# Attention scores and row maxima in two halves of two heads, with the scores issued earlier

## The chip, the cores and the metric

The kernel runs on one core of a Trainium2 chip. The metric is the device time of one execution in microseconds (us).

## The reference

The input is four sequences of 512 rows of 512 values, and for each sequence a context of 512 rows of 256.

```python
x = x + tanh(g_xattn) * selective_scan(ctx, layernorm(x))   # state-space scan, 16 states
h = rms(layernorm(x), w_ln1)                                # then a transformer layer
q, k, v = h @ wq + bq, h @ wk + bk, h @ wv + bv             # 16 heads of 32
q, k = rope(q, k)
scores = einsum('bqhd,bkhd->bhqk', q, k) * 32 ** -0.5
scores = where(causal, scores, finfo.min)
attn = softmax(scores)
x = x + einsum('bhqk,bkhd->bqhd', attn, v) @ wo             # then router, 8 experts, shared expert
```

The change concerns the line of the scores and the row maximum inside the softmax.

## The kernel before

The work runs in five rounds, numbered here -1 to 3, and an expert stage after them. Round r does the attention of sequence r and, beside it, the scan of sequence r + 1. So round -1 has only a scan, rounds 0 to 2 have both ("mixed rounds"), and round 3 has only attention. Every engine has its own instruction stream in a fixed order; semaphores alone order them against each other.

The attention of a sequence is cut into 16 quads (NQ), numbered q: block i = q // 4 of 128 query rows, and the four heads 4m to 4m + 3 with m = q % 4. A score row of a quad has W = 128 (i + 1) columns (the mask is causal), so quads 0 to 3 have 128 columns for each head, and quads 12 to 15 have 512. Four PSUM banks (SB, called "scores" in the profile) hold the scores of one quad, one bank a head. There is one such set.

For each quad, these steps follow one another:

- TensorE, `scores` (L647, L650): for the four heads a product of queries and keys (two matmul records each), then for the four heads a matmul that adds the mask. It first waits until all four exponentials of the quad before are done, as they read the same banks.
- VectorE, `row_max` (L1424): one reduction over all four banks gives the negated row maxima nm.
- ScalarE, `probs` (L1037): four exponentials EX, one a head, each with its row sum. The sum is read by a second record, ACTIVATION_READ_ACCUMULATOR.
- TensorE, `turn` (L660): each head's EX is transposed into one PSUM bank (PB; in round 3 two banks alternate).
- ScalarE, `keep_turned` (L1045): a copy to PT. The copies and the exponentials of the next quad alternate on ScalarE: copy 0, copy 1, exponential 0, exponential 1, copy 2, exponential 2, copy 3, exponential 3.
- TensorE, `weigh` (L671, L675): product with the values, after all four copies. Then `context` (L1434, L1056, L1825) normalises it, and every fourth quad `finish` makes the output product, the residual and the router's logits of the block before, in steps that are spread over the next quads. One is a product of 12 matmuls (L528) in quads 4, 8 and 12, another one of 12 narrow matmuls for the router in quads 7 and 11.

The scan of the other sequence is laced through the same streams. It has 64 pieces, four a quad. ScalarE writes a decay (L1002) into the one bank HT1 after the scan before it has read it; VectorE runs the scan (L1372); TensorE transposes the states (`turn_states`, L592) into the one bank HT0; VectorE adds them to YA (`add_state`, L1382). GpSimd makes the scan's other input (L1782). On VectorE a quad of a mixed round reads: scan 0, context, row_max of the next quad, add, scan 1, add, scan 2, add, finish, scan 3, add, invert (the reciprocal of the row sums, L1429). On TensorE it reads: scores of the next quad, then four times turn and turn_states, with finish among them, then weigh.

Of the kernel before, what the change touches and what calls it, by code (L numbers as in the profile page):

```python
# [29 lines left out]
UN = T4 * NH  # L30
HG = 4
NQ = UN // HG

MASKED = -3.0e38


def at(e, what, n):

    if n > 0:
        e.wait_ge(what, n)  # L40


def build(nc, x_in, ctx_in, gates_in, w_in_in, chan_in, xproj_in, dtproj_in, watt_in, bqk_in,
# [4 lines left out]
    ALU, ACT, AX = mybir.AluOpType, mybir.ActivationFunctionType, mybir.AxisListType  # L48
# [3 lines left out]
    with ctx:  # L52
        def sem(name):
            return ctx.enter_context(nc.semaphore(name))
# [92 lines left out]
        nm = mid("nm", [P, HG])  # L147
# [72 lines left out]
        SB = pb("scores", [P, HG, L])  # L220
# [33 lines left out]
        s_mm, mx_done, ex_done = sem("scores_ready"), sem("row_max"), sem("exp_ready")  # L254
# [268 lines left out]
        def _(pe):  # L523
# [111 lines left out]
                    pe.wait_ge(rope_s, 8 * b + m - 1)  # L635
                nc.tensor.matmul(A[m % 2][:], perm[:], QB[:, m % 2, :], start=True, stop=True).then_inc(rot_mm, 1)

            def scores(b, q):
                i, m = quad(q)
                W = P * (i + 1)  # L640
                if q == 0:
                    pe.wait_ge(v_done, T4 * b + T4)
                    pe.wait_ge(qk_done, 8 * b + 8)
                at(pe, ex_done, UN * b + HG * q)
                for a in range(HG):
                    r = HD * a
                    nc.tensor.matmul(SB[:, a, 0:W], QK[r:r + HD, m, i * P:(i + 1) * P], QK[r:r + HD, 4 + m, 0:W],  # L647
                                     start=True, stop=False)
                for a in range(HG):
                    mm = nc.tensor.matmul(SB[:, a, W - P:W], identb[:], maskb[:], start=False, stop=True)  # L650
                mm.then_inc(s_mm, 1)

# [46 lines left out]
            def round_(b, s):  # L699
                att, scn = b >= 0, s < B  # L700
                if b > 0:
                    finish(b - 1, T4 - 1, 0)
                if scn:
                    inproj(s, 0)
                    inproj(s, 1)
                if att:
                    for tt in range(T4):
                        turn_rows(b, tt)
                if scn:
                    inproj(s, 2)  # L710
                if b > 0:
                    finish(b - 1, T4 - 1, 1)
                if scn:
                    inproj(s, 3)
                if att:
                    values(b, 0)
                    values(b, 1)
                if b > 0:
                    finish(b - 1, T4 - 1, 2)
                if att:  # L720
                    values(b, 2)
                    values(b, 3)
                if scn:
                    xdbl(s)
                for m in range(8):
                    if att:
                        product(b, m)
                        if m:
                            rotate(b, m - 1)
                    if scn:  # L730
                        if m < 2:
                            du_term(s, 2 * m)
                            du_term(s, 2 * m + 1)
                        if m == 2:
                            turn_c(s)
                        if 2 <= m < 6:
                            delta(s, m - 2)
                if att:
                    rotate(b, 7)
                    scores(b, 0)  # L740
                for q in range(NQ):
                    i, m = quad(q)
                    if att and q + 1 < NQ:
                        scores(b, q + 1)
                    for a in range(HG):
                        if att:
                            turn(b, HG * q + a)
                        if scn and q:
                            turn_states(s, T4 * (q - 1) + a)
                        if att and i and (m, a) in ((0, 1), (2, 1), (3, 2)):  # L750
                            finish(b, i - 1, (0, 0, 1, 2)[m])
                    if att:
                        weigh(b, q)
                if scn:
                    for q in range(NB - T4, NB):
                        turn_states(s, q)
                    for tt in range(T4):
                        turn_z(s, tt)
# [163 lines left out]
        def _(act):  # L922
# [109 lines left out]
            def probs(b, v):  # L1032
                q, a = divmod(v, HG)
                W = P * (quad(q)[0] + 1)
                act.wait_ge(mx_done, NQ * b + q + 1)
                at(act, t_mm, UN * b + v - HG + 1)
                nc.scalar.activation(EX[:, a, 0:W], SB[:, a, 0:W], ACT.Exp, bias=nm[:, a:a + 1],  # L1037
                                     accum_out=rs[:, q % 2, a:a + 1]).then_inc(ex_done, 1)
# [272 lines left out]
        def _(dve):  # L1311
# [106 lines left out]
                nc.vector.scalar_tensor_tensor(QK[:, m, :], RC[:, m % 2, :], f, RS[:, m % 2, :],  # L1418
                                               ALU.mult, ALU.add).then_inc(qk_done, 1)

            def row_max(b, q):
                W = P * (quad(q)[0] + 1)
                dve.wait_ge(s_mm, NQ * b + q + 1)
                nc.vector.tensor_reduce(nm[:], SB[:, :, 0:W], AX.X, ALU.max, negate=True).then_inc(mx_done, 1)  # L1424

            def invert(b, q):
                dve.wait_ge(ex_done, UN * b + HG * (q + 1))
                at(dve, rw_done, NQ * b + q - 1)
                nc.vector.reciprocal(ri[:, q % 2], rs[:, q % 2]).then_inc(ri_done, 1)  # L1429
# [26 lines left out]
            def round_(b, s):  # L1456
                att, scn = b >= 0, s < B
                if att:
                    row_stats(b)
                if scn:  # L1460
                    conv(s, 0)
                if b > 0:
                    finish(b - 1, T4 - 1, 1)
                if scn:
                    conv(s, 1)
                if att:
                    for k in range(KC):
                        h1_rest(b, k)
                if scn:
                    silu_u(s, 0)  # L1470
                    silu_u(s, 1)
                    conv(s, 2)
                if b > 0:
                    finish(b - 1, T4 - 1, 2)
                if scn:
                    conv(s, 3)
                    silu_u(s, 2)
                    silu_u(s, 3)
                if b > 0:
                    finish(b - 1, T4 - 1, 3)  # L1480
                if att:
                    for tt in range(T4):
                        values(b, tt)
                if scn:
                    z_stats(s)
                    for rt in range(T4):
                        z_gate(s, rt)
                for m in range(8):
                    if att:
                        rope_out(b, m)  # L1490
                    if scn and 2 <= m < 6:
                        delta_relu(s, m - 2)
                if scn:
                    for et in range(T4):
                        delta_sum(s, et)
                        delta_u(s, et)
                if att:
                    row_max(b, 0)
                    invert(b, 0)
                for q in range(NQ):  # L1500
                    i, m = quad(q)
                    k = T4 * q
                    more = att and q + 1 < NQ
                    if scn:
                        scan(s, k)
                    if att and q:
                        context(b, q - 1)
                    if more:
                        row_max(b, q + 1)
                    if scn and q:  # L1510
                        add_state(s, k - 4)
                    if scn:
                        scan(s, k + 1)
                    if scn and q:
                        add_state(s, k - 3)
                    if scn:
                        scan(s, k + 2)
                    if scn and q:
                        add_state(s, k - 2)
                    if att and i and m != 1:  # L1520
                        finish(b, i - 1, (1, 0, 2, 3)[m])
                    if scn:
                        scan(s, k + 3)
                    if scn and q:
                        add_state(s, k - 1)
                    if more:
                        invert(b, q + 1)
                    if s == B and q == 11:
                        low_gate_up(0)
                        low_down(0)  # L1530
                if att:
                    context(b, NQ - 1)
                if scn:
                    for q in range(NB - T4, NB):
                        add_state(s, q)
                    scan_out(s)
# [526 lines left out]
```

## Time and profile before

| what | value |
|---|---|
| median of 3 runs | 1935.56 us (1935.07 to 1938.2) |
| profiled execution | 1934.3 us, of which span 1932.5 us |
| TensorE matmul busy | 1549.7 us (80%) |
| VectorE busy | 1179.2 us (61%) |
| ScalarE busy | 887.3 us (46%) |
| GpSimd busy | 810.2 us (42%) |
| mean granted TensorE clock | 0.850 |

The span is from the first to the last instruction. A share of busy time is a mean over all stages. The loops over quads run from about 276 to 445, 545 to 714, 813 to 981 and 1063 to 1182 us of the span; what stands between them are projections and the beginning of a scan, and from about 1203 us the expert stage follows. In the text a quad's times are those of the round that begins at 545 us, unless round 3 is named.

### The profile page before, as it was taken

How to read it: one execution, taken by the hardware profiler on the slowest of the kernel's cores; microseconds unless marked ns; L12 is line 12 of the kernel's file. 1: busy time of each engine (PE TensorE's matmuls, PEld its weight loads, DVE VectorE, ACT ScalarE, POOL GpSimd, SP SyncE). 2: the span in 40 equal slices, each digit the busy share in tenths (PEclk: the TensorE clock that was granted, in tenths of full speed). 3: DMA queues.
4: the chain of work that ended last, by engine and by line, in shares of the span. 5: the costliest groups of instructions: out<-in, count | busy, mean ns of one | idle time of the engine just before them, and what ended most of it. 6: DMA issues, size and time to landing. Idle time of an engine off the chain costs nothing.

```text
span 1932.5 us, 26585 instructions
## 1 busy us (share of the span) xinstructions
PE 1549.7 (80%) x9104; PEld 1184.7 (61%) x9104; DVE 1179.2 (61%) x1730; ACT 887.3 (46%) x1973; POOL 810.2 (42%) x809
## 2 busy tenths in 40 slices
PE   5246877777967778777769776899999999999995
PEld 2234545555635556445546444778888799999974
DVE  4689658887588886589863332333232566656545
ACT  4433446664366663466641563121211466666510
POOL 0595146552255541365522121144321455555544
PEclk8555976888967898868889687999999999999997
DMA  5620000210101111011101102822120577777464
GB/s 197 231 77 22 23 11 29 61 45 28 39 22 50 55 34 39 6 34 46 46 25 60 64 30 72 320 84 86 55 71 1 191 249 259 247 250 260 156 233 157
DMA packets 92373, 191.54 MB, mean 99 GB/s; under 512 B 8704, under 2 KB 25600, under 8 KB 88912
## 3 DMA queue, kind: packets, MB, share of 16 engines
q1 hardware_dynamic: 87120, 173.07, 26.2%
q0 software_dynamic: 5120, 16.78, 2.6%
q8 instruction: 74, 1.21, 0.3%
q14 instruction: 59, 0.48, 0.1%
HBM read 136.21 MB, written 53.61 MB: 98 GB/s over the span
## 4 chain that ended last, share of the span: by engine, by line
PE 42%; DVE 5%; issue 5%; ACT 3%; POOL 3%; DMA 0%; DVEq 0%; ACTq 0%; SPq 0%; POOLq 0%
PE scores L528 21%; PE bank L528 12%; PE scores L647 2%; POOL yab L1933 2%; PE bank L675 1%; PE bank L592 1%; PE bank L660 1%; DVE YA L1382 1%; ACT EX L1037 1%; PE bank L825 1%; DVE HS L1372 1%; ACT PT L1045 1%; PE scores L650 1%; DVE nm L1424 1%; ACT bank L1002 1%
## 5 line engine op out<-in xcount | busy, mean ns | idle before, releaser
L1782 POOL TENSOR_TENSOR GB<-DU,BB 128x512 f32<-128x512 f32 x256 | 327.8, 1294 | 125.7 <-DVE HS L1372 67.6
L592 PE MATMUL bank<-ident,HS 128*128 128x128 f32 x896 | 185.1, 342 | 173.0 <-DVE YA L1382 118.2
L1372 DVE TENSOR_TENSOR_SCAN HS<-bank,GB 128x512 f32<-128x512 f32 x224 | 273.4, 1220 | 47.8 <-ACT bank L1002 23.9
L592 PEld LDWEIGHTS bank<-ident,HS 128*128 128x128 f32 x896 | 125.1, 172 | 222.5 <-DVE YA L1382 157.3
L1002 ACT ACTIVATE bank<-DL,aneg 128x512 f32<-128x512 f32 x224 | 154.9, 692 | 131.8 <-DVE HS L1372 130.5
L1382 DVE SCALAR_TENSOR_TENSOR YA<-bank,Ct,YA 128x512 f32<-128x512 f32 x224 | 164.6, 735 | 28.6 <-PE bank L592 26.3
L1045 ACT ACTIVATE PT<-bank 128x128 f32<-128x128 f32 (+3 forms) x256 | 110.5, 432 | 112.8 <-PE bank L660 111.5
L528 PE MATMUL scores<-xth,wgh 128*128 128x256 f32 x552 | 158.2, 287 | 2.4 <-DVE fa L1668 1.3
L528 PE MATMUL scores<-xth,wgl 128*128 128x256 f32 x552 | 156.3, 283 | 0.0
L528 PE MATMUL scores<-xtl,wgh 128*128 128x256 f32 x552 | 156.2, 283 | 0.0
L660 PE MATMUL bank<-ident,EX 128*128 128x128 f32 x640 | 129.7, 310 | 27.8 <-ACT PT L1045 26.0
L1037 ACT ACTIVATE EX<-scores,nm 128x128 f32<-128x128 f32 (+3 forms) x256 | 133.7, 524 | 27.2 <-DVE nm L1424 26.8
L1905 POOL TENSOR_TENSOR fal<-fa,fah 128x512 fp32r<-128x512 f32 x36 | 46.4, 1290 | 201.1 <-ACT fah L1213 200.9
L528 PE MATMUL scores<-hah,wgh 128*128 128x512 f32 x320 | 125.4, 392 | 1.1 <-DVE lg L1454 1.1
L528 PE MATMUL scores<-hal,wgh 128*128 128x512 f32 x320 | 125.1, 391 | 0.0
L528 PE MATMUL scores<-hah,wgl 128*128 128x512 f32 x320 | 125.1, 391 | 0.0
L1888 POOL TENSOR_TENSOR wgl<-wgr,wgh 128x768 fp32r<-128x768 f32 x54 | 110.6, 2050 | 30.6 <-ACT wgh L1184 30.6
L660 PEld LDWEIGHTS bank<-ident,EX 128*128 128x128 f32 x640 | 81.5, 159 | 52.4 <-issue 32.3
L1634 DVE SCALAR_TENSOR_TENSOR ft<-ft,scores 128x512 f32<-128x512 f32 x36 | 24.7, 687 | 144.6 <-ACT ft L1206 144.6
L1424 DVE TENSOR_REDUCE nm<-scores 128x4 f32<-128x512 f32 (+3 forms) x64 | 95.2, 1488 | 28.6 <-PE scores L650 28.4
L1206 ACT ACTIVATE ft<-scores 128x512 f32<-128x512 f32 x36 | 21.6, 599 | 190.4 <-PE scores L528 190.4
L528 PEld LDWEIGHTS scores<-xth,wgh 128*128 128x128 f32 x552 | 105.8, 192 | 3.9 <-DVE fa L1668 1.7
(243 smaller groups left out, 3823.7 us busy)
## 6 DMA issues: line engine op xcount, KB each, us to landing
wgr<-wffn_in SPq DMA_DIRECT2D x108, 384.0 KB, 6.4
wdr<-wffn_in SPq DMA_DIRECT2D x81, 256.0 KB, 3.1
BB<-b_scratch SPq DMA_DIRECT2D x64, 256.0 KB, 3.2
xg<-V SPq DMA_DIRECT2D x1, 11776.0 KB, 40.5
xr<-xg SPq DMA_DIRECT2D x23, 512.0 KB, 5.7
yg<-ysb SPq DMA_DIRECT2D x23, 512.0 KB, 6.4
hah<-hhd SPq DMA_DIRECT2D x5, 1024.0 KB, 6.0
hal<-hhd SPq DMA_DIRECT2D x5, 1024.0 KB, 8.1
```

What stands on the lines that cost most here:

```text
L528: mm = nc.tensor.matmul(out_, parts[a](k), rhs_parts[b](k), start=(k == 0 and j == 0), stop=(k == n - 1 and j == 2))
L592: mm = nc.tensor.transpose(state_bank(s, q)[:, et * P:(et + 1) * P], HS[:, n % 2, et, tt * P:(tt + 1) * P], ident[:])
L660: mm = nc.tensor.transpose(turned_bank(b, v)[:, kb * P:(kb + 1) * P], EX[:, a, kb * P:(kb + 1) * P], ident[:])
L1002: nc.scalar.activation(decay_bank(s, k), DL[:, et, :], ACT.Exp, scale=aneg[:, et, n:n + 1]).then_inc(dA_ready, 1)
L1037: nc.scalar.activation(EX[:, a, 0:W], SB[:, a, 0:W], ACT.Exp, bias=nm[:, a:a + 1], accum_out=rs[:, q % 2, a:a + 1]).then_inc(ex_done, 1)
L1045: nc.scalar.activation(PT[:, a, 0:W], turned_bank(b, v)[:, 0:W], ACT.Copy).then_inc(pt_done, 1)
L1372: nc.vector.tensor_tensor_scan(HS[:, n % 2, et, :], decay_bank(s, k), GB[:, k % 4, :], 0.0, ALU.mult, ALU.add).then_inc(scan_done, 1)
L1382: nc.vector.scalar_tensor_tensor(YA[:, tt, :], state_bank(s, q), Ct[:, tt, n:n + 1], YA[:, tt, :], ALU.mult, ALU.add).then_inc(y_acc, 1)
L1424: nc.vector.tensor_reduce(nm[:], SB[:, :, 0:W], AX.X, ALU.max, negate=True).then_inc(mx_done, 1)
L1782: nc.gpsimd.tensor_tensor(GB[:, k % 4, :], DU[:, et, :], BB[:, n % 2, :], ALU.mult).then_inc(gb_ready, 1)
L1888: nc.gpsimd.tensor_tensor(wgl[raw][:, c, :], wgr[raw][:, c * 2 * EW:(c + 1) * 2 * EW], wgh[raw][:, c, :].bitcast(f32), ALU.subtract).then_ ...
L1905: nc.gpsimd.tensor_tensor(fal[:, b % 2, c, :], fa[:, s % 2, :], fah[:, b % 2, c, :].bitcast(f32), ALU.subtract).then_inc(f_al, 1)
```

## The change

The scores of a quad are made in two halves p = 2q + h of two heads. The reduction goes over two banks, and writes two of nm's four columns. The semaphores s_mm and mx_done count halves (NP = 2 NQ a sequence). A half waits only for its own two exponentials of the quad before. The first half of a quad is now issued one quad earlier: on TensorE ahead of the last turn of quad q the first half of quad q + 2, and on VectorE the reduction of the same half ahead of the fourth scan. The second half stays where the whole was.

```diff
@@ TensorE
-            def scores(b, q):
+            def scores(b, p):
+                q, h = divmod(p, 2)
...
-                at(pe, ex_done, UN * b + HG * q)
-                for a in range(HG):
+                at(pe, ex_done, UN * b + HG * (q - 1) + 2 * h + 2)
+                for a in (2 * h, 2 * h + 1):
...
                     scores(b, 0)
+                    scores(b, 1)
+                    scores(b, 2)
                 for q in range(NQ):
                     if att and q + 1 < NQ:
-                        scores(b, q + 1)
+                        scores(b, 2 * q + 3)
                     for a in range(HG):
+                        if att and a == 3 and q + 2 < NQ:
+                            scores(b, 2 * q + 4)
                         if att:
                             turn(b, HG * q + a)
@@ ScalarE, probs
-                act.wait_ge(mx_done, NQ * b + q + 1)
+                act.wait_ge(mx_done, NP * b + 2 * q + a // 2 + 1)
@@ VectorE
-            def row_max(b, q):
+            def row_max(b, p):
+                q, h = divmod(p, 2)
...
-                nc.vector.tensor_reduce(nm[:], SB[:, :, 0:W], AX.X, ALU.max, negate=True).then_inc(mx_done, 1)
+                nc.vector.tensor_reduce(nm[:, 2 * h:2 * h + 2], SB[:, 2 * h:2 * h + 2, 0:W], AX.X, ALU.max, negate=True).then_inc(mx_done, 1)
...
                     row_max(b, 0)
+                    row_max(b, 1)
+                    row_max(b, 2)
                     invert(b, 0)
...
                     if more:
-                        row_max(b, q + 1)
+                        row_max(b, 2 * q + 3)
...
                     if att and i and m != 1:
                         finish(b, i - 1, (1, 0, 2, 3)[m])
+                    if att and q + 2 < NQ:
+                        row_max(b, 2 * q + 4)
                     if scn:
                         scan(s, k + 3)
```

## Rows read from the trace of the kernel before

**Rows 1.** Busy time by stretch: a mixed round's loop, round 3's loop, the expert stage

```profile
core 0: us, PE busy (x) PEld busy (x) DVE busy (x) ACT busy (x) POOL busy (x), PEclk, DMA share, GB/s
...
545.00:714.00 169.00, 125.18 (x939) 85.62 (x939) 144.66 (x178) 110.57 (x296) 98.59 (x105) 0.76 0.14 43
...
1063.00:1182.00 119.00, 85.05 (x731) 54.73 (x728) 40.56 (x63) 75.68 (x244) 24.93 (x46) 0.79 0.13 45
...
1240.00:1932.50 692.50, 651.32 (x3682) 571.87 (x3680) 333.42 (x548) 261.54 (x511) 305.33 (x250) 0.97 0.48 164
```

**Rows 2.** Page, part 5: exponentials and row maxima, busy, mean ns, idle before

```profile
L1037 ACT ACTIVATE EX<-scores,nm 128x128 f32<-128x128 f32 (+3 forms) x256 | 133.7, 524 | 27.2 <-DVE nm L1424 26.8
...
L1424 DVE TENSOR_REDUCE nm<-scores 128x4 f32<-128x512 f32 (+3 forms) x64 | 95.2, 1488 | 28.6 <-PE scores L650 28.4
```

**Rows 3.** VectorE's groups by form in 545 to 714 us

```profile
L1372 DVE TENSOR_TENSOR_SCAN HS<-bank,GB 128x512 f32<-128x512 f32 x62 | 75.6, 1220 | 8.6 <-ACT bank L1002 7.4
...
L1424 DVE TENSOR_REDUCE nm<-scores 128x4 f32<-128x2048 f32 x4 | 9.1, 2286 | 2.6 <-PE scores L650 2.6
L1424 DVE TENSOR_REDUCE nm<-scores 128x4 f32<-128x1536 f32 x4 | 7.0, 1755 | 2.0 <-PE scores L650 2.0
L1424 DVE TENSOR_REDUCE nm<-scores 128x4 f32<-128x1024 f32 x4 | 4.9, 1223 | 0.8 <-PE scores L650 0.7
...
L1424 DVE TENSOR_REDUCE nm<-scores 128x4 f32<-128x512 f32 x4 | 2.7, 685 | 0.0
```

**Rows 4.** Timeline, quad 5 of a mixed round: start us, length us

```profile
597.55 1.22 DVE L1372 TENSOR_TENSOR_SCAN HS<-bank,GB 128x512 f32<-128x512 f32 x1
...
598.87 1.22 DVE L1424 TENSOR_REDUCE nm<-scores 128x4 f32<-128x1024 f32 x1
...
600.00 0.74 DVE L1382 SCALAR_TENSOR_TENSOR YA<-bank,Ct,YA 128x512 f32<-128x512 f32 x1
...
600.66 1.21 DVE L1372 TENSOR_TENSOR_SCAN HS<-bank,GB 128x512 f32<-128x512 f32 x1
...
602.70 1.22 DVE L1372 TENSOR_TENSOR_SCAN HS<-bank,GB 128x512 f32<-128x512 f32 x1 [0.18 <-ACT bank L1002]
...
603.50 0.66 PE L660 MATMUL bank<-ident,EX 128*128 128x128 f32 x2
...
604.75 1.22 DVE L1372 TENSOR_TENSOR_SCAN HS<-bank,GB 128x512 f32<-128x512 f32 x1 [0.18 <-ACT bank L1002]
```

**Rows 5.** Timeline, scores and row maxima in quad 10

```profile
650.33 1.66 PE L647 MATMUL scores<-QK 32*128 32x384 f32 x8
...
652.57 1.76 DVE L1424 TENSOR_REDUCE nm<-scores 128x4 f32<-128x1536 f32 x1 [1.15 <-PE scores L650]
```

**Rows 6.** Timeline, first router matmul and the turn behind them, quad 11

```profile
668.24 0.36 PE L528 MATMUL bank<-rth,h2h 128*128 128x10 f32 x1
...
670.80 0.90 PE L660 MATMUL bank<-ident,EX 128*128 128x128 f32 x3
```

**Rows 7.** Timeline, the row maxima read in quads 12 and 14

```profile
676.81 2.29 DVE L1424 TENSOR_REDUCE nm<-scores 128x4 f32<-128x2048 f32 x1 [1.79 <-PE scores L650]
...
701.70 2.29 DVE L1424 TENSOR_REDUCE nm<-scores 128x4 f32<-128x2048 f32 x1 [0.80 <-PE scores L650]
```

**Rows 8.** Timeline, quad 13 of round 3

```profile
1159.02 1.14 PE L647 MATMUL scores<-QK 32*128 32x512 f32 x8
...
1160.32 1.04 PE L660 MATMUL bank<-ident,EX 128*128 128x128 f32 x8
...
1162.85 0.69 ACT L1037 ACTIVATE EX<-scores,nm 128x512 f32<-128x512 f32 x1 [0.60 <-DVE nm L1424]
...
1163.53 0.68 ACT L1037 ACTIVATE EX<-scores,nm 128x512 f32<-128x512 f32 x1
1164.10 0.20 ACT L1037 ACTIVATION_READ_ACCUMULATOR EX<-scores,nm 128x1 f32 x1
1164.19 0.59 ACT L1045 ACTIVATE PT<-bank 128x512 f32<-128x512 f32 x1
...
1165.33 0.61 ACT L1045 ACTIVATE PT<-bank 128x512 f32<-128x512 f32 x1
```

More of the change, by code:

```diff
@@ L32 @@
 NQ = UN // HG
+NP = 2 * NQ
 MASKED = -3.0e38
@@ L636, in rotate @@
                 nc.tensor.matmul(A[m % 2][:], perm[:], QB[:, m % 2, :], start=True, stop=True).then_inc(rot_mm, 1)
-            def scores(b, q):
+            def scores(b, p):
+                q, h = divmod(p, 2)
                 i, m = quad(q)
                 W = P * (i + 1)
-                if q == 0:
+                if p == 0:
                     pe.wait_ge(v_done, T4 * b + T4)
                     pe.wait_ge(qk_done, 8 * b + 8)
-                at(pe, ex_done, UN * b + HG * q)
-                for a in range(HG):
+                at(pe, ex_done, UN * b + HG * (q - 1) + 2 * h + 2)
+                for a in (2 * h, 2 * h + 1):
                     r = HD * a
@@ L648, in scores @@
                                      start=True, stop=False)
-                for a in range(HG):
+                for a in (2 * h, 2 * h + 1):
                     mm = nc.tensor.matmul(SB[:, a, W - P:W], identb[:], maskb[:], start=False, stop=True)
@@ L1419, in rope_out @@
                                                ALU.mult, ALU.add).then_inc(qk_done, 1)
-            def row_max(b, q):
+            def row_max(b, p):
+                q, h = divmod(p, 2)
                 W = P * (quad(q)[0] + 1)
-                dve.wait_ge(s_mm, NQ * b + q + 1)
-                nc.vector.tensor_reduce(nm[:], SB[:, :, 0:W], AX.X, ALU.max, negate=True).then_inc(mx_done, 1)
+                dve.wait_ge(s_mm, NP * b + p + 1)
+                nc.vector.tensor_reduce(nm[:, 2 * h:2 * h + 2], SB[:, 2 * h:2 * h + 2, 0:W], AX.X, ALU.max, negate=True).then_inc(mx_done, 1)
             def invert(b, q):
```

## The prediction, made before the changed kernel was run

> **What bounds the kernel now.** I read the busy times by stretch first. The change touches only the loops over quads: three mixed rounds like the one of 169 us, and round 3 of 119 us [rows 1]. The expert stage, 692.5 us at a granted clock of 0.97, is untouched. It starts when attention has ended, so what the loops lose or gain passes through to the end.
>
> In the mixed loop VectorE is busy 144.66 of 169 us [rows 1]. Its instructions also start one behind the other, so little room is left: it is the bound there, with short waits. The page says what those waits are: the row maxima wait 28.4 us for scores in all 64 quads, and ScalarE waits 26.8 us for the row maxima [rows 2]. Of VectorE's wait a mixed round has 5.3 us [rows 3], three of them about 16, so round 3 holds the rest, about 12.5 us. In round 3 VectorE is busy 40.56 us of 119 and ScalarE 75.68 [rows 1]: no engine is full, and the chain from one engine to the next sets the time. So the two kinds of rounds need two sums.
>
> The timeline of quad 5 shows the mixed round's beat. Scans start at 597.55, 600.66, 602.70 and 604.75 [rows 4], gaps of 3.11, 2.04 and 2.05. A decay is written only after the scan before it, so a gap can't be shorter than about 2.05. The first gap holds the reduction as well, and VectorE's own work sets it.
>
> **The cost of one reduction.** The four forms take 0.685, 1.223, 1.755 and 2.286 us for 512 to 2048 elements [rows 3]: 0.535 for each 512, with 0.15 that doesn't shrink. Halves should last 0.42, 0.69, 0.95 and 1.22. Back to back, VectorE starts the next instruction 0.08 before the one ahead ends (600.00 plus 0.74, next start 600.66 [rows 4]), so in the queue a half takes 0.34, 0.61, 0.87 and 1.14, and the second instruction costs only 0.07 net. Below nothing isn't possible; the upper bound is 0.15. Over the 64 that are added this is 4.5 to 9.6 us of VectorE's time, and only where it is the bound.
>
> The Trainium skill weighs against such splitting: "VectorE: DVE Perf Modes", the section on the TRN2 errata, gives every instruction a fixed cost, 120 cycles when it reads PSUM at 0.96 GHz, and advises tiles of 512 elements or more. By an estimate from that page 64 more instructions would cost 8 us, and the halves of the first four quads (256 elements) would be the poorest. The row's 0.15 agrees with the fixed cost, and its overlap of 0.08 takes back half.
>
> **A mixed round, first gap of each quad (what is removed).** The reduction there is now a half. Of the 15 in the loop three are narrow and four are of each other width, so 3 x 0.27 + 4 x 0.53 + 4 x 0.80 + 4 x 1.07 = 10.4 us go. The scores ahead of it are halved too. In quad 10 they begin at 650.33 and the reduction starts at 652.57 after a wait of 1.15 [rows 5]; with 0.8 less of products and 0.2 less of mask most of the wait goes. The longest, 1.79 in quad 12 [rows 7], leaves some 0.6. So 4.7 of the 5.3 us of waits go [rows 3]. Nothing else holds scan 1 back: its decay follows the first copy, which waits for the first turn, and that stands behind the same scores and comes earlier by the same amount. Together -15.1 us.
>
> **A mixed round, third gap (what is added).** Fourteen halves (two narrow, four of each other width) now stand ahead of the fourth scan: 2 x 0.34 + 4 x 0.61 + 4 x 0.87 + 4 x 1.14 = 11.2 us. VectorE has some slack there: scan and add take 1.14 + 0.66 = 1.80 of a gap of 2.05 (the idle 0.18 ahead of the scan at 604.75 [rows 4]). Eight of the gaps hold no finish step and give back 0.25 each, 2.0 us.
>
> Are their scores ready in time? In quad 5 the turn ahead of which they are put starts at 603.50, 0.80 after the scan at 602.70 [rows 4]. A half of the products and mask of that width takes about 1.0, so it is ready at 1.85, and VectorE arrives at 1.80: no wait. The two exponentials it waits for stand on ScalarE right behind the third decay and end before. Quads 7 and 11 are different: the router's matmuls are ahead of it on TensorE. In quad 11 they run from 668.24 to 670.80 [rows 6] and VectorE stands then anyway; the half scores come behind them, at the slow clock of that moment about 1.3 long: +1.2 there, +0.4 in quad 7, +0.2 in quad 13. Later in quad 11 ScalarE's lag covers 0.5 of it. Together +1.3.
>
> What is queued behind the new waits: on VectorE scan 3, its add and invert (ScalarE's next decay waits for the scan, GpSimd's widening for invert); on TensorE the last turn and turn_states, and behind them the fourth copy and weigh. The turn starts later by 0.8 to 1.3, but the fourth copy stands on ScalarE behind the fourth decay, which hides it except for 0.1 to 0.4; that lies beside the late scan, so I count it once, at nothing. If that cover were gone it would cost up to 0.4 in 14 quads, 5.6 a round.
>
> Quad 14 has no such half, so its saving is whole: 1.07 + 0.80 [rows 7]. At the loop's start scores and reduction of the third half delay scan 0 by 0.1 to 0.25, since VectorE waits there for all four exponentials anyway: +0.1.
>
> Sum of a mixed round: -15.1 + 11.2 - 2.0 + 1.3 + 0.1 = -4.5 us. Three: -13.5.
>
> **Round 3.** In quad 13 scores start at 1159.02, the first turn at 1160.32, the first exponential at 1162.85 after 0.60 of waiting for nm, the fourth copy at 1165.33 [rows 8]. Afterwards: first turn 0.6 earlier (half the scores); copies 0 and 1 earlier by as much; exponential 0 has its maximum from a quad ago and starts right behind copy 1, so the second exponential, whose row sum was read by 1164.30, is done about 1.25 earlier, at 1163.05. Then the new half of scores (0.77 at this fast clock) and the last turn (0.6) stand ahead of the fourth copy: 1164.45, against 1165.33, a gain of 0.9. Without the new half in the way it would have been more: TensorE had that turn done long before, and now it is late. For narrow quads the same sum gives about nothing, as the exponentials and copies are short against the inserted scores. I take 0.9 for the eight quads 7 to 14, 0.7 more for 14 (nothing is inserted there), 0.1 for the first seven: 8.6, and less 0.6 for quad 12, where VectorE's weight splits hold up the context: -8.0.
>
> **The sum.** -13.5 - 8.0 = -21.5 against the profiled 1934.3: 1912.8. The median of the runs is 1.3 above the profiled execution: 1914.
>
> **Rivals.**
> 1. *VectorE takes it back.* In the mixed rounds VectorE is full, and moving a reduction from one gap to another gives nothing there: the price is the same work plus 64 fixed parts. For it: 144.66 busy of 169 [rows 1]. Against it: the 5.3 us of waits are real idle time, and so are the 0.18s. If the halves wait as long for their scores in the third gap as the whole did in the first, the mixed rounds are at -1 to +1 each, and only round 3 gives: 1927.
> 2. *The inserted scores hold up the loop (slower).* The first half stands on TensorE ahead of the last turn and states, and of weigh, through single banks. If VectorE's new reduction waits x longer than reckoned in each of 42 mixed quads, and the later copy isn't hidden, the loss is 42x. At x = 0.5 the whole gain is gone. The granted clock speaks for it (0.76 in the mixed loop [rows 1]; at 1.2 GHz, half of full, a wide half of scores takes 1.3 to 1.5 us). Against it: in quad 5 the reckoned margin is -0.05. At x = 0.8 the sum is +12: 1947.
> 3. *More than reckoned.* The halves decouple enough that nearly all 28.4 us of waits go and the third gaps hide more: -32, about 1903.
> 4. *No change that can be measured:* gains of the two sums are eaten by a lower clock in the compressed loops, 1935.
>
> **How the numbers follow.** What a measurement of this kernel can tell from no change is about 0.2%, 3.9 us. Chances: forecast 0.52 (1906 to 1921), rival 1 0.20, rival 3 0.10, rival 4 0.06, rival 2 0.12. Faster takes the forecast, rival 3 and nearly all of rival 1: 0.81. Same: 0.08 (rival 4 and the edge of rival 1). Slower: 0.11. The unknown terms are the fixed part (0.07 or 0.15 each: 5 us), the cover of the fourth copy (to 17 us over three rounds) and round 3 (4 to 12). The range, 1900 to 1933, leaves out rival 2, rival 4 and the low tail.
>
> **What would show it.** The 128 reductions should last 0.42 to 1.22 us. In quads 5, 9 and 13 of a mixed round the first gap should be shorter by 0.5 to 1.1 and the third longer by 0.4 to 0.9. VectorE's wait for scores in a mixed round should fall from 5.3 to 2 to 3 us, most of it in quads 7 and 11. The mixed loop should last about 164.5 us and round 3's about 111. ScalarE's wait for nm should be nearly gone; in round 3 it should wait for the last turn instead. The prediction is wrong if the new reduction waits over half a microsecond in most quads, or if weigh moves back against the scans.

## The result, and the profile after

The changed kernel takes 1955.05 us (median of 4 runs, 1953.62 to 1955.65), the kernel before on the same chip 1935.32 (1933.48 to 1938.2). The ratio is 1.010, with a 95% interval of 1.0082 to 1.0117: 1% slower. The forecast was 1914 us, with a range of 1900 to 1933.

The busy times of the same stretches of the changed kernel (a mixed round's loop, round 3's loop) answer to [rows 1]:

```profile
core 0: us, PE busy (x) PEld busy (x) DVE busy (x) ACT busy (x) POOL busy (x), PEclk, DMA share, GB/s
...
549.50:720.00 170.50, 140.22 (x935) 93.30 (x935) 143.23 (x190) 109.03 (x294) 96.26 (x104) 0.74 0.13 41
...
1078.00:1206.50 128.50, 106.71 (x733) 64.99 (x731) 42.82 (x79) 75.74 (x244) 24.95 (x46) 0.72 0.12 41
```

VectorE and ScalarE do what they did. TensorE has as many instructions, but is busy 140 instead of 125 us in the mixed round and 107 instead of 85 in round 3. The groups of the whole run say on which instructions. First the products of scores before, then products and row maxima after (the latter answer to [rows 2]):

```profile
L647 PE MATMUL scores<-QK 32*128 32x256 f32 (+3 forms) x512 | 76.9, 684 | 29.8 <-ACT EX L1037 21.2 <-issue 6.4 <-DVE QK L1418 2.2
```

```profile
L650 PE MATMUL scores<-QK 32*128 32x256 f32 (+3 forms) x512 | 139.6, 633 | 34.0 <-ACT EX L1044 25.3 <-issue 6.4 <-DVE QK L1425 2.2
...
L1432 DVE TENSOR_REDUCE nm<-scores 128x2 f32<-128x256 f32 (+3 forms) x128 | 104.7, 820 | 66.9 <-PE scores L653 66.6
```

The same 512 records have nearly the same mean length (633 ns, before 684), but together they cover 139.6 us instead of 76.9. Before, they lay on top of one another; now fewer do. VectorE's wait for scores grows from 28.4 to 66.6 us. It should have fallen.

The timeline shows it at single groups. Quad 7 of a mixed round, and the scores issued after quad 12 in round 3:

```profile
626.71 1.22 DVE L1379 TENSOR_TENSOR_SCAN HS<-bank,GB 128x512 f32<-128x512 f32 x1 [0.18 <-ACT bank L1009]
...
627.35 0.36 PE L529 MATMUL bank<-rth,h2h 128*128 128x10 f32 x1
...
629.98 1.65 PE L650 MATMUL scores<-QK 32*128 32x384 f32 x4
...
632.00 0.96 DVE L1432 TENSOR_REDUCE nm<-scores 128x2 f32<-128x768 f32 x1 [1.74 <-PE scores L653]
...
632.87 1.21 DVE L1379 TENSOR_TENSOR_SCAN HS<-bank,GB 128x512 f32<-128x512 f32 x1
...
1183.53 1.13 PE L650 MATMUL scores<-QK 32*128 32x512 f32 x4
```

Two heads (x4, two records each) take 1.65 us where four took 1.66 [rows 5], and 1.13 where four took 1.14 [rows 8]. A half of the scores costs as much as the whole. In quad 7 it stands, with masks, behind the router's matmuls; VectorE waits, and the fourth scan starts 6.16 us after the third (626.71 to 632.87).

Where the time is, loop by loop (worked out from the starts of the 64 reciprocals L1429/L1437, one a quad, first to sixteenth of each round, in us):

| | round 0 | round 1 | round 2 | round 3 |
|---|---|---|---|---|
| before | 163.3 | 163.5 | 161.4 | 111.4 |
| after | 166.3 | 166.6 | 166.8 | 121.6 |

The loops lose 3.0, 3.1, 5.4 and 10.2, together 21.7; the spans differ by 21.4. So the loops account for the whole difference, and round 3 for half of it. (Outside them some 3 us are lost between the loops and 3.6 are gained behind the last reciprocal.)

### The profile page after: what moved, and what is told of

Read it like the earlier page. It is cut to its first block, busy times and chain, and to the rows that moved or that the text cites. A ratio compares the mean times of both kernels' runs of the same rounds, so it can differ in the third digit from the quotient of the medians.

```text
span 1953.9 us, 26649 instructions
## 1 busy us (share of the span) xinstructions
PE 1621.3 (83%) x9104; PEld 1221.2 (63%) x9104; DVE 1184.3 (61%) x1794; ACT 888.4 (45%) x1973; POOL 809.2 (41%) x809
## 4 chain that ended last, share of the span: by engine, by line
PE 42%; issue 5%; DVE 5%; POOL 3%; ACT 3%; DMA 0%; DVEq 0%; SPq 0%; ACTq 0%; POOLq 0%
PE scores L529 21%; PE bank L529 12%; PE scores L650 3%; POOL yab L1945 2%; PE bank L593 1%; PE bank L663 1%; DVE YA L1389 1%; DVE HS L1379 1%; PE bank L832 1%; PE bank L678 1%; ACT EX L1044 1%; ACT PT L1052 1%; PE scores L653 1%; DVE nm L1432 1%; POOL lal L1938 1%
## 5 line engine op out<-in xcount | busy, mean ns | idle before, releaser
L593 PE MATMUL bank<-ident,HS 128*128 128x128 f32 x896 | 196.8, 359 | 150.0 <-DVE YA L1389 94.8
L593 PEld LDWEIGHTS bank<-ident,HS 128*128 128x128 f32 x896 | 136.3, 182 | 196.6 <-DVE YA L1389 124.2
L1389 DVE SCALAR_TENSOR_TENSOR YA<-bank,Ct,YA 128x512 f32<-128x512 f32 x224 | 164.7, 735 | 33.1 <-PE bank L593 30.7
L650 PE MATMUL scores<-QK 32*128 32x256 f32 (+3 forms) x512 | 139.6, 633 | 34.0 <-ACT EX L1044 25.3
L663 PE MATMUL bank<-ident,EX 128*128 128x128 f32 x640 | 138.3, 326 | 13.7 <-ACT PT L1052 12.9
L1432 DVE TENSOR_REDUCE nm<-scores 128x2 f32<-128x256 f32 (+3 forms) x128 | 104.7, 820 | 66.9 <-PE scores L653 66.6
L1213 ACT ACTIVATE ft<-scores 128x512 f32<-128x512 f32 x36 | 21.5, 598 | 190.3 <-PE scores L529 190.3
```

The lines of the kernel that those rows point to most:

```text
L593: mm = nc.tensor.transpose(state_bank(s, q)[:, et * P:(et + 1) * P], HS[:, n % 2, et, tt * P:(tt + 1) * P], ident[:])
L663: mm = nc.tensor.transpose(turned_bank(b, v)[:, kb * P:(kb + 1) * P], EX[:, a, kb * P:(kb + 1) * P], ident[:])
L1389: nc.vector.scalar_tensor_tensor(YA[:, tt, :], state_bank(s, q), Ct[:, tt, n:n + 1], YA[:, tt, :], ALU.mult, ALU.add).then_inc(y_acc, 1)
L1432: nc.vector.tensor_reduce(nm[:, 2 * h:2 * h + 2], SB[:, 2 * h:2 * h + 2, 0:W], AX.X, ALU.max, negate=True).then_inc(mx_done, 1)
```

## The experiments

Three theories stood against each other at first. *Theory 1:* the price of a half is wrong, because the products of four heads run side by side and two heads take as long. *Theory 2:* the place of the early half, ahead of the last turn, holds the loop up (rival 2 of the prediction). *Theory 3:* the fixed cost of 64 more VectorE instructions.

**Two groups, nothing else.** The waits, the one reduction and the place stay as before:

```diff
-                for a in range(HG):
-                    nc.tensor.matmul(SB[:, a, 0:W], ..., start=True, stop=False)
-                for a in range(HG):
-                    mm = nc.tensor.matmul(SB[:, a, W - P:W], identb[:], maskb[:], start=False, stop=True)
+                for h in range(2):
+                    for a in (2 * h, 2 * h + 1):
...
+                        nc.tensor.matmul(SB[:, a, 0:W], ..., start=True, stop=False)
+                    for a in (2 * h, 2 * h + 1):
+                        mm = nc.tensor.matmul(SB[:, a, W - P:W], identb[:], maskb[:], start=False, stop=True)
```

> The kernel before, with one thing changed: TensorE issues the products of heads 0 and 1, their masks, then the products of heads 2 and 3, their masks, with nothing of another quad between. Waits, the one reduction and all places stay. Theory 1 (the four heads' products run side by side in the array, and two heads alone take as long as four): the products' busy time rises from 77 us to about 135 to 140, the first gap of most mixed quads gets longer, and the time rises by 25 to 50 us. Theory 2 (the place of the early half is what costs, a half costs half): the time stays within 4 us of before.

Measured: 1985.31 us against 1934.19, ratio 1.0254 (1.0234 to 1.0274), 51 us more, just above the 25 to 50 that I gave. The products are busy 139.5 us:

```profile
L648 PE MATMUL scores<-QK 32*128 32x256 f32 (+3 forms) x512 | 139.5, 632 | 27.6 <-ACT EX L1038 19.0 <-issue 6.4 <-DVE QK L1419 2.2
L1425 DVE TENSOR_REDUCE nm<-scores 128x4 f32<-128x512 f32 (+3 forms) x64 | 95.3, 1489 | 76.7 <-PE scores L651 76.7
```

This is the changed kernel's busy time, from an order of four groups of instructions alone. Theory 2 can't give it: nothing was moved to another place. What now stands between the two groups of products is the masks of heads 0 and 1.

**Four groups of one head.** As above, but product and mask of one head, then of the next.

```diff
                 for a in range(HG):
...
                     nc.tensor.matmul(SB[:, a, 0:W], ..., start=True, stop=False)
-                for a in range(HG):
                     mm = nc.tensor.matmul(SB[:, a, W - P:W], identb[:], maskb[:], start=False, stop=True)
```

> The kernel before, but TensorE issues the product and the mask of one head, then of the next: four groups of one head instead of one group of four. Waits and places stay. Theory 1 (products in different rows of the array run side by side only if no other matmul stands between, and a group takes the same time whatever its number of heads): products 77 us busy with one group and 139.5 with two come to 250 to 280 with four, the time to 2060 to 2110 us. Rival (the second group was late for another reason, the switch between product and mask): busy time grows by less than half of that, below 200 us.

Measured: 2152.60 us against 1933.77, ratio 1.1131 (1.1112 to 1.115).

```profile
L647 PE MATMUL scores<-QK 32*128 32x256 f32 (+3 forms) x512 | 295.8, 671 | 26.1 <-ACT EX L1036 17.5 <-issue 6.4 <-DVE QK L1417 2.2
```

One, two and four groups: 76.9, 139.5 and 295.8 us. The time goes with the number of groups, not with the number of products. Single groups show it with the clock held apart: with 512 columns a group of four, two or one heads lasts 1.14, 1.13 or 1.12 us where the granted clock is at its upper level, and 2.09, 2.08 or 2.07 where it is at the lower one. The busy time came a little over the expected 250 to 280, and the kernel 43 us over what I gave as its upper end. The Trainium skill states that such products can run in parallel: "TensorEngine Tiling (Array Packing)", the section on key properties, says that tiles of the array can load weights and multiply in parallel, and "TensorE: Matmul & The Clock Gate", Part 3, gives 3.07 times for four products of 32 rows. This case's trace agrees in kind and shows more in size: 295.8 / 76.9 is 3.8 in busy time.

**Halved reductions alone.** The scores whole, the reduction in two instructions:

```diff
-                nc.vector.tensor_reduce(nm[:], SB[:, :, 0:W], AX.X, ALU.max, negate=True).then_inc(mx_done, 1)
+                for h in range(2):
+                    nc.vector.tensor_reduce(nm[:, 2 * h:2 * h + 2], SB[:, 2 * h:2 * h + 2, 0:W], ...).then_inc(mx_done, 1)
...
-                act.wait_ge(mx_done, NQ * b + q + 1)
+                act.wait_ge(mx_done, 2 * (NQ * b + q) + a // 2 + 1)
```

> The kernel before, its scores whole, but each reduction in two halves of two banks, one behind the other, and exponentials 0 and 1 wait for the first half only. Theory 1: the cost of the change isn't here; mixed rounds lose up to 1 us each by the second instruction, round 3 gains 3 to 6 us because exponential 0 starts half a reduction earlier, together -5 to +1 us. Theory 3 (the fixed part of 64 more VectorE instructions is the cost): +5 to +10 us or more.

Measured: 1931.26 us, ratio 0.9984 (0.9975 to 0.9994). Theory 3 falls: the extra instructions cost nothing net (exponential 0 also starts half a reduction earlier here).

**Both halves at the old place.** The changed kernel, nothing early:

```diff
-                    scores(b, 2)
...
+                        scores(b, 2 * q + 2)
                         scores(b, 2 * q + 3)
...
-                        if att and a == 3 and q + 2 < NQ:
-                            scores(b, 2 * q + 4)
```

and the same for row_max on VectorE.

> The changed kernel with its early halves moved back: both halves of the scores of the next quad at the old place, one behind the other, and both half reductions at the old place. Theory 1: the products stay at 135 to 140 us busy, and now both halves stand ahead of the first turn, so it's slower than before by 20 to 45 us, not faster than the changed kernel. Theory 2 (the early place ahead of the last turn is what costs): back at the time of before, within 5 us.

Measured: 1974.66 us, ratio 1.021 (1.0195 to 1.0226). Moving the early half back makes the kernel 20 us slower than the changed one (1955.05). So the early place helps, and theory 2 falls as the cause. The runs make a ladder: before 1934, two groups +51, then halved reductions together with waits and counts by halves -11, then the early half -20, and the changed kernel stands at +20.

**A half at the price of a half.** The changed kernel, but in quads 4 to 15 a product makes only the last half of its columns and leaves out the rest:

```diff
+                    lo = W - max(P, W // 2)
-                    nc.tensor.matmul(SB[:, a, 0:W], QK[...], QK[r:r + HD, 4 + m, 0:W], ...)
+                    nc.tensor.matmul(SB[:, a, lo:W], QK[...], QK[r:r + HD, 4 + m, lo:W], ...)
```

> The changed kernel, all its places and waits kept, but each product of scores in quads 4 to 15 only makes the last half of its columns (the rest of the work, masks and reductions too, is whole, on what stands in the bank). Two heads then cost about what the prediction reckoned, half of what the whole quad did; quads 0 to 3 keep the full price. Theory 1 (the price of the half alone was wrong): the products' busy time falls to about 80 to 90 us and the time to 1905 to 1925 us, near the prediction. Theory 2 (the place costs whatever the half's price): it stays above 1940 us.

Measured: 1927.97 us, ratio 0.9965 (0.9951 to 0.9978). That is 27 us less than the changed kernel and the sign of the forecast, but 14 us short of 1914, and above the 1905 to 1925 that I gave. Theory 1 is the larger part, 27 us of the 41 by which the forecast was missed. It may be more, since a group with half the columns costs more than half of a whole one:

```profile
L651 PE MATMUL scores<-QK 32*128 32x128 f32 (+2 forms) x512 | 97.4, 468 | 35.8 <-ACT EX L1045 27.1
```

That is 97.4 us against 76.9 before, and above the 80 to 90 that I expected. At the upper level of the clock 256 columns take 0.70 us where 512 take 1.14, 192 take 0.59 where 384 take 0.93, and 128 take 0.49 where 256 take 0.71; quads 0 to 3 keep the whole price. So this run tests a price of 0.6 to 0.7, not the half that I had assumed. The quad times, from reciprocal to reciprocal in the second mixed round, show where it gains and loses:

| quad | 0 to 3 | 4 | 5 | 6 | 7 | 8 | 9 | 10 | 11 | 12 | 13 | 14 |
|---|---|---|---|---|---|---|---|---|---|---|---|---|
| before | 36.19 | 13.77 | 9.28 | 10.12 | 10.15 | 12.92 | 9.88 | 11.49 | 12.24 | 14.71 | 10.74 | 12.04 |
| after | 37.08 | 13.18 | 9.80 | 9.93 | 13.12 | 13.33 | 10.76 | 10.69 | 14.08 | 12.97 | 11.72 | 9.90 |
| half columns | 35.69 | 13.48 | 9.63 | 9.94 | 12.47 | 12.48 | 10.12 | 10.53 | 13.47 | 12.91 | 10.87 | 9.89 |

Quads 10, 12 and 14 gain what was forecast or more (1.0, 1.8, 2.1). Quads 7 and 11 lose 2.3 and 1.2.

**The early half ahead of the router's matmuls.** Those are the two quads in which it stands behind the router's twelve matmuls. So I moved it ahead of them there, in the changed kernel and in the one with half the columns:

```diff
-                        if att and a == 3 and q + 2 < NQ:
+                        if att and a == 3 and q + 2 < NQ and not (i and m == 3):
                             scores(b, 2 * q + 4)
...
+                        if att and a == 2 and q + 2 < NQ and i and m == 3:
+                            scores(b, 2 * q + 4)
                         if att and i and (m, a) in ((0, 1), (2, 1), (3, 2)):
                             finish(b, i - 1, (0, 0, 1, 2)[m])
```

> The changed kernel, but in quads 7 and 11 TensorE issues the early half ahead of the router's twelve matmuls instead of behind them. Theory 1 (in these two quads it is the queue behind the router's matmuls that costs, beside the price of the half): quad 7 shorter by about 2 us and quad 11 by about 1.5 in each mixed round, together 8 to 12 us less than the changed kernel, 1943 to 1947 us. Rival (what ahead stands doesn't matter, the half's own length delays the last turn either way): within 3 us of the changed kernel.

> The same move as in the run before, in the kernel whose products of scores in quads 4 to 15 make only the last half of their columns (that part of the work is left out). With both the price that the prediction assumed and the queue cleared, the time should come to 1914 to 1921 us if these two explain the miss, and stay at 1926 to 1929 if the queue behind the router is no part of it.

Measured: 1964.65 us, ratio 1.015 (1.0133 to 1.0167), and with half the columns 1932.78 us, ratio 0.9996 (0.9984 to 1.0009). Both are slower than without the move, by 10 and 5 us. My expectation fell. The trace of the first shows why it couldn't help in the mixed rounds, in quad 7:

```profile
632.99 1.65 PE L650 MATMUL scores<-QK 32*128 32x384 f32 x4
...
634.73 0.36 PE L529 MATMUL bank<-rth,h2h 128*128 128x10 f32 x1
...
637.47 0.17 DVE L1464 COPY lg<-bank 128x10 f32<-128x10 f32 x1 [3.52 <-PE bank L529]
637.55 0.95 DVE L1434 TENSOR_REDUCE nm<-scores 128x2 f32<-128x768 f32 x1
```

VectorE copies the logits ahead of the reduction. Now it waits 3.52 us for the router; in the changed kernel it waited 1.51 for the router ahead of that copy and then 1.74 for the scores. The sum of both on TensorE is the same, and whichever is second ends last. What the two quads pay is the length of both together. Of the extra time of the first kernel's profiled execution, 5 us lie in round 0's loop (171.6 us against 166.3) and 3 behind the last reciprocal. For the second I can't place the 5 us: its profiled execution, 1940.72 us, is the longest of its ten (the shortest took 1930.35) and has 7.6 us more in round 3's loop (119.7 against 112.1). I didn't trace either to a cause.

**A version that gains.** The runs say: keep the four products together, halve only the reduction. Then the second half can go where VectorE has slack, behind scan 1. The first such kernel also counted the first two masks alone, with the waits of VectorE and ScalarE by halves:

```diff
-                for a in range(HG):
-                    mm = nc.tensor.matmul(SB[:, a, W - P:W], identb[:], maskb[:], start=False, stop=True)
+                for h in range(2):
+                    for a in (2 * h, 2 * h + 1):
+                        mm = nc.tensor.matmul(SB[:, a, W - P:W], identb[:], maskb[:], start=False, stop=True)
+                    if h == 0:
+                        mm.then_inc(s_mm, 1)
...
                     if more:
-                        row_max(b, q + 1)
+                        row_max(b, q + 1, 0)
                     if scn and q:
                         add_state(s, k - 4)
                     if scn:
                         scan(s, k + 1)
+                    if more:
+                        row_max(b, q + 1, 1)
```

> The kernel before, all four heads' products issued side by side as there and at the old place, but the masks of heads 0 and 1 first with a count of their own, and the reduction in halves: the first at the old place, the second behind scan 1. Theory 1 (keep the four products together, decouple only what costs VectorE nothing): 3 to 10 us faster than before, some 2 us of it in each mixed round because the gap behind scan 1 has 0.25 us of slack, and 2 to 5 in round 3. Theory 3 (fixed costs of 64 more VectorE instructions decide): no faster than the kernel with halved reductions alone, 1931 us or more.

Measured: 1913.73 us, ratio 0.9885 (0.9868 to 0.9902), 20 us faster and twice what I expected at most. The two parts alone, first only the move with one count of scores as before, then only the split masks with both reductions at the old place:

> The kernel before with the reduction in halves and the second half behind scan 1; masks and the count of scores stay whole. If the move is what made the run with masks and maxima halved fast (1914 us), this comes to 1912 to 1920 us. If the earlier count of the first two masks did it, this stays near the kernel with halved reductions alone, 1928 to 1933 us.

> The kernel before with masks, their count and the reduction in halves, both half reductions at the old place, one behind the other. If the early count is what made the run with masks and maxima halved fast, this comes to 1912 to 1920 us; if the move did it, 1926 to 1932 us (the first count comes only 0.1 to 0.2 us earlier).

Measured: 1909.90 us for the move, ratio 0.9878 (0.9862 to 0.9893), and 1928.54 for the masks, ratio 0.9971 (0.9959 to 0.9982). The move does it: 21 us less than halved reductions alone (1931.26). Quad 10 of its second mixed round, VectorE's rows:

```profile
641.87 0.96 DVE L1424 TENSOR_REDUCE nm<-scores 128x2 f32<-128x768 f32 x1 [0.41 <-PE scores L650]
642.74 0.74 DVE L1382 SCALAR_TENSOR_TENSOR YA<-bank,Ct,YA 128x512 f32<-128x512 f32 x1
643.40 1.21 DVE L1372 TENSOR_TENSOR_SCAN HS<-bank,GB 128x512 f32<-128x512 f32 x1
644.53 0.93 DVE L1424 TENSOR_REDUCE nm<-scores 128x2 f32<-128x768 f32 x1
645.38 0.74 DVE L1382 SCALAR_TENSOR_TENSOR YA<-bank,Ct,YA 128x512 f32<-128x512 f32 x1
646.04 1.21 DVE L1372 TENSOR_TENSOR_SCAN HS<-bank,GB 128x512 f32<-128x512 f32 x1
```

VectorE doesn't wait between the halves, and the decay of scan 2 is written while it reduces. The wait ahead of the first half, 0.41 us against 1.15 [rows 5], has another reason: the four products take 0.93 us here, at the upper level of the clock, and took 1.66 before, at the lower one. VectorE's busy share of the loop rises to 150 of 168.5 us:

```profile
536.50:705.00 168.50, 123.32 (x1000) 86.88 (x1000) 150.08 (x200) 113.30 (x300) 99.35 (x107) 0.80 0.16 46
```

In the profiled execution (1906.33 us, the shortest of its four) the loops take 157.1, 157.6, 156.7 and 107.0 us, 21 less than before. (That stretch holds a little more than one loop: 1000 matmuls against 939 [rows 1].)

## Why the prediction was wrong

**The step that failed** is the price of a half: that half of the scores takes half the time ("A half of the products and mask of that width takes about 1.0", in "third gap"; "0.77 at this fast clock", in "Round 3"; "with 0.8 less of products", in "first gap"). A half takes all of it: 1.65 against 1.66, 1.13 against 1.14. It cost where the new half was inserted, ahead of the last turn and the fourth scan. The third gaps of a mixed round grew by 20.1 us where 10.5 were forecast, and round 3 lost 10.2 where 8.0 were to be gained. In the first gap the same wrong price did no harm, as the table below shows. The profile before could have told it: eight matmul records with 512 columns end 1.14 us after the first starts [rows 8], and the mean for one record is 684 ns (the first group line in the section on the result), so they must overlap. In the trace the starts of four records lie within 0.02 us, in two groups of four. I divided a group's length by its heads without looking at whether the heads follow one another. And of costs that speak against splitting I weighed only the fixed one of an instruction on VectorE.

**Point by point.**

- *What bounds the kernel:* right. All of the difference is in the loops.
- *The reduction's price:* right. Halves last 0.42, 0.69, 0.95 and 1.22 us by forecast; the second mixed round of the changed kernel shows

```profile
L1432 DVE TENSOR_REDUCE nm<-scores 128x2 f32<-128x1024 f32 x8 | 9.7, 1218 | 3.7 <-PE scores L653 3.7
L1432 DVE TENSOR_REDUCE nm<-scores 128x2 f32<-128x768 f32 x8 | 7.6, 954 | 2.9 <-PE scores L653 2.8
L1432 DVE TENSOR_REDUCE nm<-scores 128x2 f32<-128x512 f32 x8 | 5.5, 686 | 1.6 <-PE scores L653 1.6
L1432 DVE TENSOR_REDUCE nm<-scores 128x2 f32<-128x256 f32 x6 | 2.5, 417 | 2.2 <-PE scores L653 2.2
```

- *VectorE's wait in a mixed round:* forecast 2 to 3 us. The four rows hold 10.4; between the first and the last reciprocal of that round it is 8.6, against 5.3 before and 4.4 with halved columns. Of the 8.6 all but 0.1 stand ahead of the fourth scan, at nine early halves, and all nine ran at the lower level of the clock. In quad 5 the half's scores start where the turn used to. But the products take 1.22, and it is 1.59 until the reduction starts, where I reckoned about 1.0 with masks; VectorE waits 0.64:

```profile
602.08 1.22 DVE L1379 TENSOR_TENSOR_SCAN HS<-bank,GB 128x512 f32<-128x512 f32 x1
...
604.66 1.21 DVE L1379 TENSOR_TENSOR_SCAN HS<-bank,GB 128x512 f32<-128x512 f32 x1
...
606.70 1.23 DVE L1379 TENSOR_TENSOR_SCAN HS<-bank,GB 128x512 f32<-128x512 f32 x1 [0.18 <-ACT bank L1009]
...
607.62 1.22 PE L650 MATMUL scores<-QK 32*128 32x256 f32 x4
...
609.21 0.69 DVE L1432 TENSOR_REDUCE nm<-scores 128x2 f32<-128x512 f32 x1 [0.64 <-PE scores L653]
609.82 1.21 DVE L1379 TENSOR_TENSOR_SCAN HS<-bank,GB 128x512 f32<-128x512 f32 x1
```

  The scans show both gaps of the quad: the first is 2.58 us and was 3.11, the third is 3.12 and was 2.05 [rows 4].

- *A mixed round:* forecast -4.5, measured +3.0 to +5.4, and -1.3, -2.1 and +0.3 with halved columns. The gaps between the starts of the scans, summed over the quads of the second mixed round (from the trace, in us), part it by the prediction's own terms:

| | first gaps | second | third | fourth |
|---|---|---|---|---|
| before | 58.1 | 30.7 | 42.7 | 30.1 |
| after | 42.0 | 30.7 | 62.8 | 29.3 |
| half columns | 41.1 | 30.7 | 58.6 | 29.2 |

  The first gaps fall by 16.1, where 15.1 were forecast; those of quads 5, 9 and 13 by 0.53, 0.79 and 1.07, as the prediction said they would. The third gaps grow by 20.1 instead of 10.5, and in those three quads by 1.1, 1.7 and 2.1 instead of 0.4 to 0.9. With halved columns they still grow by 5.4 more than forecast. Of this 3.1 us are quads 7 and 11, and 2.0 are quads 1, 3, 5 and 9, in which I had counted on 0.25 us of slack each and no wait, and VectorE waits 0.23 to 0.42 for the scores. (The gaps without a finish step are also seven, and not the eight of the sum, which is 0.25.) In quad 7 the router's twelve matmuls start 0.21 us apart in the changed kernel and with halved columns, and 0.11 apart in quad 7 of the kernel before, in all three mixed rounds: their starts cover 2.35 instead of 1.23 us, as at the lower and the upper of the clock's two levels. In quad 11 they cover 2.35 in all three kernels. That is 1.1 of the 2.3 us that quad 7 loses.
- *Round 3:* forecast -8.0, measured +10.2, and +0.7 with halved columns. Quad 13, on which I built it, goes from 8.24 to 7.40 with halved columns, -0.84 for the 0.9 forecast. But quads 8 and 12 take 1.2 and 1.5 more. There the twelve matmuls of the output product take 4.6 and 4.5 us with halved columns (5.5 and 4.9 in the changed kernel), 3.0 and 3.0 before: the instructions are the same, and some or all of them run at the lower level. Quads 1 and 2, whose columns weren't halved, take 0.8 more each. ScalarE's waits moved as forecast: inside the loops it no longer waits for nm (11.7 us before, 0 in the changed kernel), and its copies in round 3 wait for the turns instead, 44.2 us against 29.8.
- *The rivals:* rival 2 came closest, in sign and place. Taken as what the third gaps of the second mixed round grew beyond the forecast, its x is 0.7 us (9.6 in fourteen halves), above its break-even of 0.5. Two things drive it together, the half's price and the lower level of the clock, at which a half of 384 columns takes 1.65 us and not 0.92. Rival 1's reason, that a reduction moved to another gap gives nothing in a full VectorE, is shown wrong by the moved second half: 1909.90 us against 1931.26 with both halves at the old place. In the gaps of its second mixed round, the first fell by 10.9 us against before, and the second, into which fifteen halves were put (11.5 us at the prediction's prices), grew by 7.3.

**What stays open.** Why the clock stays at the lower level in quads 7, 8 and 12 of the changed kernel isn't settled: I had no experiment that sets it alone. The mean granted clock of the mixed loop is 0.74 against 0.76 and that of round 3 0.72 against 0.79, with TensorE busier in both. The loops with halved columns are 2.4 us shorter than before where 21.5 were forecast. Of these 19 us some 3.4 are the clock in quad 7 (three rounds of 1.1) and 2.6 are quads 8 and 12 of round 3. Some of the rest is the price, as this run's half costs 0.6 to 0.7 of a whole and not 0.5; how much, no run shows. (Another 2.8 us of the profiled execution's gain lie outside the loops.) Nor is the gain of the moved reduction explained to its size, 21 us in the loops. By quads of the second mixed round it is -1.85 in quad 4 and -0.4 to -1.2 in each of quads 10 to 14, with +1.4 in quad 7. A part of these is the clock and not the move itself: the twelve matmuls of the output product in quad 4 take 3.0 us instead of 4.5, the router's in quad 7 take 2.7 instead of 1.5, and the scores of quad 10 take 0.93 instead of 1.66. No experiment took the two apart.

## What to carry to other kernels

Before a group of small matmuls is split, see whether its records overlap: compare the group's length with the mean of one. Here one, two and four products of 32 rows in different rows of the array took the same time, so splitting four into two and two saved nothing and brought TensorE's busy time for them from 76.9 to 139.5 us. The price was paid in the gap into which work had been put, and not in the one from which it was taken. To decouple engines, halve the consumer (the reduction), leave the producer whole, and put the second half where its engine waits for another anyway.

## What the runs showed of the hardware that I had not expected

- Four heads' products of 32 x 128 by 512 columns in different rows, two records each, take 1.14 us together, two take 1.13 and one takes 1.12. 64 such groups are busy 76.9 us, 128 are 139.5, 256 are 295.8. A mask matmul of 128 rows between them is enough to separate the groups.
- A busier TensorE didn't get more clock: 0.76 granted at 125 us busy of 169, 0.74 at 140 of 170.5, and 0.80 at 123 of 168.5. These don't say which comes first, as the same instructions are also busy longer at the lower level.
